# State-space stage with its loads issued at once, a transposed input and output, tables scaled first

## The chip, the cores and the metric

The kernel runs on all 8 cores of one Trainium2 chip, as one launch. A core has TensorE (PE, with its weight loads shown as PEld), VectorE (DVE), ScalarE (ACT), GpSimd (POOL) and SyncE (SP, which issues every DMA here). The metric is the device time of the slowest core in microseconds (us); lower is better.

## What is computed (the reference, cut)

Eight parts follow each other, each added to a residual stream `x` of shape (2, 1024, 128). Only the first is touched by nearly the whole change:

```python
x = x + state_space(layernorm(x))        # "mamba", the stage of this study
x = x + ffn_transformer(layernorm(x))    # rotary local attention, two layers
x = x + causal_attention(layernorm(x))
x = x + ffn_transformer(layernorm(x))
x = x + rope_attention(layernorm(x))     # 16 heads of 8
x = x + sign_linear(layernorm(x))
x = x + multi_head_attention(layernorm(x))   # 16 heads of 64, relative bias
x = x + sign_linear(layernorm(x))

def state_space(x):
    x_inner, z = split(x @ W_in)
    xc = silu(causal_conv4(x_inner) + conv_b)
    dt = softplus(xc @ W_dt + b_dt); Bm = xc @ W_B; Cm = xc @ W_C
    state_t = exp(-dt_t) * state_{t-1} + (dt_t * xc_t) outer B_t
    y_t = state_t . C_t
    return ((y + D * xc) * silu(z)) @ W_out
```

## The kernel before, in words

**Division.** Four cores share one batch entry. Each of them computes the first six parts for all 1024 positions, redundantly; in the last two parts each has its own 256 queries (`xq`), so the output of a core is 256 x 128. The stream is held transposed, features on the 128 partitions: `xT` is [128, 1024].

**Stages and gates.** Every engine runs its own instruction list. Between stages stands a `gate`: each of PE, ACT, DVE and POOL adds one to a semaphore and waits for all four. SP waits for the same semaphore before it issues a stage's loads. The order is load, gate, `mamba`, gate, `tf` (first transformer), and so on to `linear_own`, gate, store.

**Load.** SP issues seven loads. The input comes as 8 tiles of 128 positions x 128 features (`xin`). PE turns each tile (line 241) into PSUM and DVE copies two halves to `xT` (line 248). POOL sets three small columns and then executes one drain for each of 39 semaphores that start from one (`seeded`; they belong to the third and seventh parts).

**Mamba.** SP issues its four loads (line 305: weights `m_w`, matrices `m_qmat`, masks `m_gmask`, bias `m_bdt`), then `load_late_sp` issues the transformers' weights `wl` and the first rotary table `rot` (lines 233, 234). A layer norm (PE lines 184 and 187, ACT 192, 196, 198, DVE 203) gives `nT`; PE projects it (line 317, 8 matmuls of 128x512); DVE copies one half to `m_xi` (588) and runs the four-tap convolution on it, 16 instructions, 4 for each of 4 blocks (lines 577 and 581); ACT applies SiLU. All of POOL's memsets here are of lines 518 to 520.

Then comes the *chunk part*. The 1024 positions are 8 chunks of 128, handled in NP = 4 pairs. For each pair PE makes dt, B and C (329, 337), ACT and DVE the softplus (`m_dtt`) and dt*x (`m_dtx`), PE and ACT two exponentials `m_ea` (347, 471), POOL `m_xe` (526) and a masked product `m_gm` (563; DVE has another), PE the chunk's contribution to the state in PSUM bank 5 (`states`, 356), and DVE carries the state from chunk to chunk (`carry`, lines 622 and 626, `m_hst`).

Last is the *scan part*: 4 pairs x 8 levels = 32 steps k. A step is a matmul of cumulated dt (`decay`, line 400), its exponential on ACT (514, `m_ev`), `m_xv` = exponential x dt*x on POOL (546), PE's matmul with masks or state (441), a multiplication on DVE (681) and an accumulation on DVE (659, or 655 at level 0). Decays run two steps ahead through PSUM banks 5, 6 and 7. In the third pair (m = 2), POOL also scales the first rotary table by the q and k scales, 8 instructions of 128x512 (line 556), two after each of the first four `m_xv`. After each pair PE turns the sum (418), DVE adds the skip (666) and POOL gates (536); PE projects half of the result at step 22 and the other at the end (408), and DVE adds it to `xT` (672).

**Store.** After the last gate PE turns `xq` (line 2167), DVE copies it (2172) and SP stores it (2177).

**The half-width value tiles.** In `multi` (the seventh part) the values' tile is declared as `("vc", [P, 2, NT, 2, DH if self.own else P])`, 64 columns for each head where the core has its own queries. That line reads the same before and after the change.

## Time and profile before

| what | value |
|---|---|
| median of 3 runs | 1123.3 us (1121.51 to 1124.03) |
| the profiled execution's own time | 1123.98 us |
| its span, slowest core (5) | 1122.2 us |
| spans of the eight cores | 1111.5 to 1122.2 us |
| mean granted TensorE clock, by core | 0.937 to 0.946 |
| busy in the span: PE, DVE, ACT, POOL | 83%, 54%, 50%, 16% |

The span runs from the first to the last instruction of one core; the execution's time is 1.8 us more. Busy shares are averages over eight unlike stages, so the change has to be read from the stretches that it touches: 0 to 169 us (load and mamba) and the last 4 us (store). Below, "granted clock" is the share of TensorE's full 2.4 GHz that the chip granted; 0.50 is 1.2 GHz.

### The profile page before, as it was taken

To read this page: it belongs to the slowest core of one execution; us is meant where nothing else is said; L and a number is where in the kernel's file an instruction comes from. 1 tells how busy PE (TensorE), PEld (TensorE's weight loads), DVE (VectorE), ACT (ScalarE), POOL (GpSimd) and SP (SyncE) were. 2 spreads that over 40 slices of the span, in tenths; PEclk is the share of its full clock that TensorE was granted. 3 is DMA by queue.
4 is the path that set the end of the run, shared out by engine and by line. 5 is a ranking of instruction groups with operands and counts; after the bars stand their busy time and mean duration, and the time that the engine had idled before them with its cause. 6 is when DMAs were issued, how large, how long until landed. Compare 5 with 4: busy or idle time off the path is not lost. (4 is left out here: it accounts for less than half of the span.)

```text
span 1122.2 us, 14915 instructions; the slowest of 8 cores (1111.5 to 1122.2 us)
## 1 busy us (share of the span) xinstructions
PE 930.9 (83%) x5689; PEld 452.7 (40%) x5689; DVE 608.3 (54%) x893; ACT 566.2 (50%) x801; POOL 175.6 (16%) x171
## 2 busy tenths in 40 slices
PE   4579776799988667779899766999999996699996
PEld 2335442444444233334444323732222222466664
DVE  0576674465665232557656432978888803544341
ACT  2432215677766324666777321057667673345541
POOL 1045944000000220000000020000000004043442
PEclk8888988999999989899999988999999999799998
DMA  6300006143240000331323026600000002200000
GB/s 183 112 1 1 0 1 155 39 95 75 54 95 21 14 1 12 90 93 38 90 57 77 1 65 127 99 1 1 1 1 1 1 1 86 44 1 2 1 1 8
DMA packets 20889, 48.97 MB, mean 44 GB/s; under 512 B 5465, under 2 KB 12049, under 8 KB 19473
## 3 DMA queue, kind: packets, MB, share of 16 engines
q1 hardware_dynamic: 20818, 48.01, 18.0%
q8 instruction: 46, 0.75, 0.3%
q14 instruction: 25, 0.20, 0.1%
HBM read 21.46 MB, written 1.72 MB: 21 GB/s over the span
## 5 line engine op out<-in xcount | busy, mean ns | idle before, releaser
L2123 DVE TENSOR_REDUCE ra_mx<-ps 128x1 f32<-128x512 f32 x256 | 162.0, 685 | 47.8 <-PE ps L1966 47.6
L2068 ACT ACTIVATE ra_pt<-ps 128x1024 f32<-128x1024 f32 x128 | 123.8, 1023 | 42.8 <-PE ps L1983 42.7
L1966 PE MATMUL ps<-ra_ks,ra_qs 72*128 72x512 bf16 x256 | 90.6, 385 | 9.5 <-DMA ra_ks<-parts 8.7
L1143 DVE TENSOR_TENSOR ab<-ps,rot 128x1024 f32<-128x1024 f32 x32 | 39.2, 1224 | 79.7 <-ACT sq L1051 55.8
L1983 PE MATMUL ps<-ra_qs,ra_ks 73*128 73x512 bf16 x256 | 75.6, 380 | 4.7 <-ACT ra_pt L2068 4.5
L882 PE MATMUL ps<-hA,wl 128*128 128x512 f32 x128 | 64.1, 624 | 7.2 <-DVE nT L203 6.4
L1996 PE MATMUL ps<-ra_pt,ra_vc 128*32 128x512 f32 x512 | 68.2, 605 | 0.6 <-ACT ra_pt L2068 0.6
L1394 POOL TENSOR_TENSOR cm_acc<-cm_acc,cm_pt 128x64 f32<-128x64 f32 (+3 forms) x64 | 50.7, 792 | 96.4 <-ACT cm_pt L1594 95.2
L1065 ACT ACTIVATE pt<-ps 128x1024 f32<-128x1024 f32 x32 | 32.8, 1025 | 51.4 <-PE ps L905 51.0
L1594 ACT ACTIVATE cm_pt<-ps 128x64 f32<-128x64 f32 (+3 forms) x64 | 26.2, 410 | 58.0 <-PE ps L1465 57.8
L968 PE MATMUL ps<-xcf,wl 128*128 128x512 f32 x96 | 47.7, 639 | 7.0 <-DVE xcf L1190 5.7
L1457 PE MATMUL ps<-cm_qm,cm_kk 128*128 128x32 f32 (+7 forms) x256 | 48.9, 315 | 4.3 <-DVE cm_bm L1723 4.0
L1161 DVE SCALAR_TENSOR_TENSOR qk<-ps,ab 128x1024 f32<-128x1024 f32 x32 | 39.2, 1225 | 20.7 <-ACT ps L1060 18.1
L1966 PEld LDWEIGHTS ps<-ra_ks,ra_qs 72*128 72x128 bf16 x256 | 21.0, 97 | 72.5 <-DVE ra_mx L2123 36.0
L892 PE MATMUL ps<-sq,headw 64*64 64x512 f32 x256 | 36.6, 643 | 16.2 <-ACT pt L1065 16.2
L1151 DVE TENSOR_TENSOR ab<-xw,rot 128x1024 f32<-128x1024 f32 x32 | 39.1, 1223 | 18.6 <-DMA xw<-xs 18.4
L1046 ACT ACTIVATE xs<-ps 128x1024 f32<-128x1024 f32 x32 | 32.8, 1024 | 32.1 <-PE ps L882 32.1
L1457 PEld LDWEIGHTS ps<-cm_qm,cm_kk 128*128 128x128 f32 x256 | 40.3, 195 | 16.9 <-issue 8.7
L514 ACT ACTIVATE m_ev<-ps 128x512 f32<-128x512 f32 x32 | 19.1, 597 | 55.1 <-PE ps L400 55.1
L1938 PE MATMUL ps<-ra_wo,ident 128*128 128x256 f32 (+1 forms) x132 | 46.4, 459 | 0.0
L192 ACT ACTIVATE lns<-ps 128x512 f32<-128x512 f32 (+1 forms) x15 | 8.7, 583 | 72.0 <-PE ps L184 72.0
L928 PEld LDWEIGHTS ps<-vs,pt 128*64 128x64 f32 x512 | 34.1, 144 | 27.0 <-issue 27.0
(271 smaller groups left out, 1824.7 us busy)
## 6 DMA issues: line engine op xcount, KB each, us to landing
xw<-xs SPq DMA_DIRECT2D x128, 128.0 KB, 2.3
vs<-va SPq DMA_DIRECT2D x24, 260.0 KB, 3.2
rot<-in_rot SPq DMA_DIRECT2D x2, 2048.0 KB, 17.4
wl<-in_wl SPq DMA_DIRECT2D x2, 1606.5 KB, 16.1
ra_qs<-parts SPq DMA_DIRECT2D x12, 192.0 KB
vs<-va SPq DMA_DIRECT2D x12, 130.0 KB, 3.5
parts<-ra_pc SPq DMA_DIRECT2D x6, 256.0 KB, 2.2
cm_w<-in_cm_w SPq DMA_DIRECT2D x1, 1536.0 KB, 7.4
```

What stands on the lines that cost most here:

```text
L882: mm = pe.matmul(bank[self.PROJ + j], wl[:, self.layer(u), w:w + P], hA[:, self.layer(u), u % NG * GW:(u % NG + 1) * GW], start=True, stop ...
L968: mm = pe.matmul(bank[b + x], wl[:, self.layer(u), w:w + P], xcf[:, :], start=True, stop=True)
L1143: v.tensor_tensor(ab[:, 0, :, :], ps[:, self.PROJ:self.PROJ + 2, :], rotl[l][:, 0, :, g * GW:(g + 1) * GW], ALU.mult).then_inc(self.rot_do ...
L1161: v.scalar_tensor_tensor(qk[:, q:kept + 1:kept - q, :], ps[:, self.NORM:self.NORM + 2, :], 1e12, ab[:, 0, :, :], ALU.min, ALU.mult).then_i ...
L1394: p.tensor_tensor(acc[:, :, q0:q1], acc[:, :, q0:q1], pt, ALU.add).then_inc(self.acc_done, 1)
L1457: mm = pe.matmul(bank[e % 2][:, c0:c0 + q1 - q0], self.kk[:, n % 2, h, j * P:(j + 1) * P], self.qm[:, n % 2, h, q0:q1], start=h == 0, stop ...
L1938: pe.matmul(bank[6][:, 0:width], ident[:, :], self.wo[:, :, :].rearrange("p u f -> p (u f)")[:, 0:width], start=True, stop=True)
L1966: pe.matmul(bank[b], self.qs[0:self.TERMS, u, h, q0:q0 + P], self.ks[0:self.TERMS, u, h, a * GW:(a + 1) * GW], start=True, stop=True)\
L1983: mm = pe.matmul(bank[h], self.ks[0:self.TERMS + 1, u, h, j * P:(j + 1) * P], self.qs[0:self.TERMS + 1, u, h, half * GW:(half + 1) * GW], ...
L1996: mm = pe.matmul(bank[6][32 * h:32 * h + 32, :], self.vc[:, u, j, h, :], self.pt[:, e % 4, h % 2, :], start=j == 0, stop=j == TB - 1, skip ...
L2068: a.activation(self.pt[:, e % 4, :, :], ps[:, 2 * pair:2 * pair + 2, :], ACT.Exp, scale=float(RD) ** -0.5)\
L2123: v.tensor_reduce(self.mx2[:, z % 2, k:k + 1], bank[self.at("row", r)], AX_X, ALU.max).then_inc(self.max_done, 1)
```

## The change

The input arrives transposed from the host, and each core's output leaves transposed. SP issues all loads of load and mamba, and the transformers' weights and first table, in one list before the first gate, in a new order. PE's transposes and DVE's copies at both ends are gone; instead PE runs two matmuls on zeros (`m_bct`) ahead of the layer norm. Waits on the loads are split (`centre_loaded`, `in_loaded`, `w_loaded`, `loaded`, `table_loaded`, `wl_loaded`). POOL's drains move behind mamba; the table's scaling moves from the scan to the start of mamba. `m_ea` has four buffers for two, `m_xi` shares its memory with `m_xv` and `m_tv` (together `m_xt`), the last pair's unused second state matmul goes, decays 0 and 1 no longer wait for the last carry, and that carry and decay 2 come after step 0.

```diff
         def load_sp(sp):
+            sp.dma_start(centrew[:, :], ins["centrew"]).then_inc(centre_loaded, 16)
+            sp.dma_start(meanw[:, :], ins["meanw"]).then_inc(centre_loaded, 16)
+            for g in range(NG):
+                sp.dma_start(group(xT, g), ins["x"][:, g * GW:(g + 1) * GW]).then_inc(in_loaded, 16)
+            sp.dma_start(mamba.wm[:, :], ins["wm"]).then_inc(mamba.w_loaded, 16)
             sp.dma_start(ident[:, :], ins["ident"]).then_inc(const_loaded, 16)
-            sp.dma_start(xin[:, :, :], ins["x"].rearrange("b (t p) f -> p (b t) f", p=P)).then_inc(in_loaded, 16)
...
+            sp.dma_start(wl[:, 0, :], ins["wl"][0]).then_inc(table_loaded, 16)
+            sp.dma_start(rotl[0][:, :, :, :], ins["rot"]).then_inc(table_loaded, 16)
+            sp.dma_start(wl[:, 1, :], ins["wl"][1]).then_inc(wl_loaded, 16)
...
         def load_pool(p):
+            p.memset(mamba.bct[:, :, :, :], 0.0).then_inc(mamba.pads_set, 1)
...
+        def seed_pool(p):
+
             for s in seeded:
                 p.drain().then_inc(s, 1)
...
             def pe(self, pe):
+                pe.wait_ge(self.pads_set, 1)
+                for k in range(2):
+                    pe.matmul(bank[3], self.bct[:, 0, 0, :], self.bct[:, 0:2, :, :], start=True, stop=True)
+                pe.wait_ge(centre_loaded, 32)
+                pe.wait_ge(in_loaded, 16 * NG)
                 ln_x.pe(pe, LN_CALLS["mamba"])
-                pe.wait_ge(self.loaded, 64)
+                pe.wait_ge(self.w_loaded, 16)
...
+                pe.wait_ge(const_loaded, 64)
+                pe.wait_ge(self.loaded, 48)
...
-                    for b in range(2):
+                    for b in range(2 if m < self.NP - 1 else 1):
...
-                    if k == 0:
+                    if k < 2:
+                        pe.wait_ge(self.e_ready, self.ENDS - 1 + k)
+                    elif k == 2:
                         pe.wait_ge(self.h_done, 2 * (TB - 1))
...
-                    if k + 2 < steps:
+                    if 0 < k < steps - 2:
                         decay(k + 2)
...
+                    if k == 0:
+                        decay(2)
...
                 def end_decay(m, k):
-                    if k == 0:
-                        need(a, self.x_ready, m - 1)
-                    else:
-                        need(a, self.h_done, 4 * (m - 1))
...
             def pool(self, p):
-                p.memset(self.bct[:, :, :, :], 0.0).then_inc(self.pads_set, 1)
                 p.memset(self.hst[:, :, :], 0.0).then_inc(self.pads_set, 1)
-                p.wait_ge(self.loaded, 64)
+                p.wait_ge(table_loaded, 32)
+                for kind in range(2):
+                    for j in range(2):
+                        i = WL_V + V_QK + 2 * kind + j
+                        for g in range(NG):
+                            t = rotl[0][:, kind, j, g * GW:(g + 1) * GW]
+                            p.tensor_scalar(t, t, wl[:, 0, i:i + 1], None, ALU.mult).then_inc(tables_ready, 1)
+                p.wait_ge(self.loaded, 48)
...
+                    if k == 0:
+                        carry(self.NP - 1)
                     if k >= 1:
                         accumulate(k - 1)
...
-        def store_pe(pe):
-            for t in range(SQ // P):
-                mm = pe.transpose(bank[0][:, t * P:(t + 1) * P], xq[:, t * P:(t + 1) * P], ident[:, :])
-            mm.then_inc(oxpose_ready, 1)
...
-            sp.wait_ge(oxpose_used, 1)
-            sp.dma_start(out.rearrange("(t p) f -> p t f", p=P), yout[:, :, :]).then_inc(stored, 16)
+            sp.dma_start(out, xq[:, :]).then_inc(stored, 16)
...
+                if stage is mamba:
+                    seed_pool(eng)
                 gate(eng)
```

SP's list at the start of the program, before. The shape behind a name is the tile's partitions x f32 elements (a bf16 tile for `identb`).

```order
L222 DMA ident<-in_ident 128x128
L223 DMA xin<-in_x 128x8x128
L224 DMA identb<-in_identb 128x128
...
L228 DMA own<-in_own 128x4
L305 DMA m_w<-in_wm 128x1548
L305 DMA m_qmat<-in_qmat 128x1280
L305 DMA m_gmask<-in_gmask 128x1024
L305 DMA m_bdt<-in_b_dt 128x256
L233 DMA wl<-in_wl 128x3213 x2
L234 DMA rot_49<-in_rot 128x4096
```

The same list in the change.

```order
L221 DMA centrew<-in_centrew 128x128
L222 DMA meanw<-in_meanw 128x128
L224 DMA xT<-in_x 128x512 x2
L225 DMA m_w<-in_wm 128x1548
L226 DMA ident<-in_ident 128x128
...
L230 DMA m_bdt<-in_b_dt 128x256
L231 DMA m_qmat<-in_qmat 128x1280
L232 DMA m_gmask<-in_gmask 128x1024
L233 DMA wl<-in_wl 128x3213
L234 DMA rot_49<-in_rot 128x4096
L235 DMA wl<-in_wl 128x3213
```

The input and the layer norm's two matrices now lead, `m_w` follows, and the table comes ahead of the second half of `wl`; no gate stands within the list any more.

POOL's list in the scan part of the third pair, before.

```order
L546 TENSOR_TENSOR m_xv<-m_ev,m_dtx 128x512 x2
L556 TENSOR_SCALAR rot_49<-rot_49,wl 128x512 x2
L546 TENSOR_TENSOR m_xv<-m_ev,m_dtx 128x512
L556 TENSOR_SCALAR rot_49<-rot_49,wl 128x512 x2
L546 TENSOR_TENSOR m_xv<-m_ev,m_dtx 128x512
```

POOL's list at the start of mamba in the change, up to the chunk part's first product.

```order
L516 MEMSET m_xt 128x2x3
L517 MEMSET m_hst 128x2048
L524 ISA
L524 TENSOR_SCALAR rot_49<-rot_49,wl 128x512 x8
L530 TENSOR_TENSOR m_xe<-m_ea,m_dtx 128x512
L558 TENSOR_TENSOR m_gm<-m_gmask,m_gs 128x896
```

All eight scalings now stand between the memset of `m_hst` and the first `m_xe`.

DVE's list where the chunk part meets the scan, before.

```order
L622 TENSOR_TENSOR m_ht<-m_hst,m_ea 64x256
L626 TENSOR_TENSOR m_hst<-m_ht,ps 64x256
L681 TENSOR_TENSOR m_tv<-m_ev,ps 128x512 x2
L655 SCALAR_TENSOR_TENSOR m_uu<-m_dtx,m_diag,m_tv 128x256 x2
L681 TENSOR_TENSOR m_tv<-m_ev,ps 128x512
```

The same place in the change.

```order
L675 TENSOR_TENSOR m_xt<-m_ev,ps 128x512
L616 TENSOR_TENSOR m_ht<-m_hst,m_ea 64x256
L620 TENSOR_TENSOR m_hst<-m_ht,ps 64x256
L675 TENSOR_TENSOR m_xt<-m_ev,ps 128x512
L649 SCALAR_TENSOR_TENSOR m_uu<-m_dtx,m_diag,m_xt 128x256 x2
```

The last carry has moved behind the first multiplication of the scan.

## Rows read from the trace of the kernel before

**Rows 1.** The page's chain that ended last, shares by engine.

```profile
PE 30%; DVE 7%; ACT 4%; DMA 3%; issue 2%; SPq 1%; POOLq 0%; POOL 0%; DVEq 0%; ACTq 0%
```

**Rows 2.** Timeline of 0 to 46 us: start, length, engine, line, idle before.

```profile
8.25 1.97 PE L241 MATMUL ps<-ident,xin 128*128 128x128 f32 x8 [8.25 <-DMA own<-in_own]
...
11.03 3.78 PE L184 MATMUL ps<-xT,centrew 128*128 128x512 f32 x4 [0.81 <-DVEq L153]
...
11.07 1.80 POOL L519 MEMSET m_bct<- 128x2048 f32 x1
...
17.93 0.69 DVE L203 TENSOR_TENSOR nT<-ps,lns 128x512 f32<-128x512 f32 x1 [6.98 <-ACT lns L198]
...
23.17 8.75 PE L317 MATMUL ps<-nT,m_w 128*128 128x512 f32 x16 [5.88 <-DMA m_bdt<-in_b_dt]
...
42.43 2.33 DVE L581 SCALAR_TENSOR_TENSOR m_xc<-m_xi,m_w,m_xc 128x512 f32<-128x512 f32 x3
```

**Rows 3.** Timeline of core 4, the same part: layer norm.

```profile
10.12 3.37 PE L184 MATMUL ps<-xT,centrew 128*128 128x512 f32 x4 [0.81 <-DVEq L153]
...
15.84 0.69 DVE L203 TENSOR_TENSOR nT<-ps,lns 128x512 f32<-128x512 f32 x1 [5.81 <-ACT lns L198]
```

**Rows 4.** DMA issues of 0 to 60 us: KB each, median us to landing.

```profile
rot<-in_rot SPq DMA_DIRECT2D x1, 2048.0 KB, 23.9
m_w<-in_wm SPq DMA_DIRECT2D x1, 774.0 KB, 7.1
...
xin<-in_x SPq DMA_DIRECT2D x1, 512.0 KB, 6.2
```

**Rows 5.** The instructions on `rot`: durations in ns, first and last start.

```profile
L556 POOL TENSOR_SCALAR rot<-rot,wl x8: 1557/1557/1728, 120.1 to 134.7; 128x512 f32<-128x512 f32 x8
...
L234 SPq DMA_DIRECT2D rot<-in_rot x1: 640/640/640, 15.4 to 15.4; - x1
```

**Rows 6.** Timeline of the chunk part, to the scan's first decays.

```profile
56.06 1.27 POOL L526 TENSOR_TENSOR m_xe<-m_ea,m_dtx 128x512 f32<-128x512 f32 x1 [41.44 <-ACT m_ea L471]
...
74.92 2.92 POOL L563 TENSOR_TENSOR m_gm<-m_gmask,m_gs 128x896 f32<-128x896 f32 x1
75.83 2.29 DVE L622 TENSOR_TENSOR m_ht<-m_hst,m_ea 64x256 f32<-64x256 f32 x1
...
85.55 5.49 PE L400 MATMUL ps<-m_dtt,m_qmat 128*128 128x512 f32 x6 [0.58 <-DVE m_hst L626]
```

**Rows 7.** Timeline of the scan: level 0 of pairs 1 to 3, and pair 2.

```profile
104.84 1.03 PE L441 MATMUL ps<-m_hst,m_bct 128*128 128x256 f32 x4
...
120.31 1.03 PE L441 MATMUL ps<-m_hst,m_bct 128*128 128x256 f32 x4
...
128.87 3.10 POOL L556 TENSOR_SCALAR rot<-rot,wl 128x512 f32<-128x512 f32 x2
...
130.72 0.92 DVE L659 TENSOR_TENSOR m_uu<-m_uu,m_tv 128x512 f32<-128x512 f32 x1
...
144.57 1.03 PE L441 MATMUL ps<-m_hst,m_bct 128*128 128x256 f32 x4
```

**Rows 8.** Waits of 120.3 to 144.5 us: total, times, longest.

```profile
PE ps L441 <- POOL m_xv L546: 7.2, 4, 2.3
```

**Rows 9.** Line 659 from 85 to 170 us: min, median, max ns.

```profile
L659 DVE TENSOR_TENSOR m_uu<-m_uu,m_tv x28: 677/1023/2551, 96.2 to 160.7; 128x512 f32<-128x512 f32 x28
```

**Rows 10.** Timeline around mamba's last gate, and of the store.

```profile
163.20 1.40 POOL L536 TENSOR_TENSOR m_zs<-m_zs,m_ee 128x256 f32<-128x256 f32 x2 [5.07 <-DVE m_ee L666]
...
168.48 0.69 DVE L672 TENSOR_TENSOR xT<-xT,ps 128x512 f32<-128x512 f32 x1 [4.96 <-PE ps L408]
...
169.27 3.78 PE L184 MATMUL ps<-xT,centrew 128*128 128x512 f32 x4 [0.83 <-DVEq L153]
...
1118.18 0.43 DVE L1789 TENSOR_TENSOR xq<-xq,sq_t 128x256 f32<-128x256 f32 x1
...
1119.99 0.39 SPq L2177 DMA_DIRECT2D y<-yout  x1
```

More of the change, by code:

```diff
@@ L135, in build @@
         wl_loaded = plain_sem("wl_loaded")
+        table_loaded = plain_sem("table_loaded")
         tables_ready = plain_sem("tables_ready")
@@ L245, in load_dve @@
-        def load_dve(v):
-            for g in range(NG):
-                v.wait_ge(xpose_ready, g + 1)
-                v.tensor_copy(group(xT, g), bank[g][:, :])
+            sp.dma_start(mamba.bdt[:, :], ins["b_dt"].partition_broadcast(P)).then_inc(mamba.loaded, 16)
+            sp.dma_start(mamba.qmat[:, :, :], ins["qmat"]).then_inc(mamba.loaded, 16)
+            sp.dma_start(mamba.gmask[:, :, :], ins["gmask"]).then_inc(mamba.loaded, 16)
+            sp.dma_start(wl[:, 0, :], ins["wl"][0]).then_inc(table_loaded, 16)
@@ L302, in sp @@
             def sp(self, sp):
-                for dst, src in ((self.wm[:, :], ins["wm"]), (self.qmat[:, :, :], ins["qmat"]),
-                                 (self.gmask[:, :, :], ins["gmask"]), (self.bdt[:, :], ins["b_dt"].partition_broadcast(P))):
-                    sp.dma_start(dst, src).then_inc(self.loaded, 16)
+                pass
             def wide(self, m):
@@ L629, in dve @@
                 v.wait_ge(self.pads_set, 3)
-                for i in range(self.NP + 3):
+                for i in range(self.NP + 2):
                     if i < self.NP:
@@ L2193, in _ @@
                 stage.sp(sp, *call)
-                if stage is mamba:
-                    load_late_sp(sp)
             sp.wait_ge(stage_done, 4 * (n + 1))
@@ L2311, in pack @@
     f = lambda n: np.asarray(a[n])
-    out = {"x": f("L0_attn_a_x"), "b_dt": f("L0_attn_a_b_dt")}
+    out = {"b_dt": f("L0_attn_a_b_dt")}
     dbc = np.concatenate([f("L0_attn_a_W_dt"), f("L0_attn_a_W_B"), f("L0_attn_a_W_C")], 1)
@@ L2367 @@
     x = np.asarray(inputs["L0_attn_a_x"])
-    cores = [{**shared, "x": np.ascontiguousarray(x[c // QUARTERS][None]), **core_constants(c % QUARTERS)} for c in range(CORES)]
+    cores = [{**shared, "x": np.ascontiguousarray(x[c // QUARTERS].T), **core_constants(c % QUARTERS)} for c in range(CORES)]
     ins = {n: nc.dram_tensor("in_" + n, a.shape, mybir.dt.from_np(a.dtype), kind="ExternalInput").ap()
            for n, a in cores[0].items()}
-    out = nc.dram_tensor("y", (SQ, P), F32, kind="ExternalOutput").ap()
+    out = nc.dram_tensor("y", (P, SQ), F32, kind="ExternalOutput").ap()
     build(nc, ins, out)
@@ L2374 @@
                                    core_ids=list(range(CORES))).results
-    y = np.stack([results[c]["y"] for c in range(CORES)]).reshape(x.shape[0], QUARTERS, SQ, P)
-    return np.ascontiguousarray(y.transpose(0, 2, 1, 3)).reshape(x.shape)
+    y = np.stack([results[c]["y"] for c in range(CORES)]).reshape(x.shape[0], QUARTERS, P, SQ)
+    return np.ascontiguousarray(y.transpose(0, 3, 1, 2)).reshape(x.shape)
 def core_constants(r):
```

88 lines of the change are left out of this document (28 added, 60 removed).

## The prediction

> **What bounds the kernel now.** I read the page's chain first: most of the span goes through PE and its engines' hand-overs, and only 3% through DMA [rows 1]. That is an average over eight stages, seven of which the change leaves alone, so I went to the timeline of the two stretches that it touches. The reader should look in each for the wait that ends last.
>
> In the load, PE first works at 8.25 us, when the last constant has landed; the layer norm starts at 11.03, after transposes, copies and a gate; its first half is done at 17.93 + 0.69 = 18.62, but the projection waits until 23.17 for the last of the four loads that were issued only behind the gate [rows 2]. So two DMA waits and one gate are in line, and they end in the projection, 23.17 + 8.75 = 31.92. From there DVE's convolution sets the pace, to 42.43 + 2.33 = 44.76 [rows 2].
>
> In the scan, level 0 of pair 1 starts at 104.84, of pair 2 at 120.31, of pair 3 at 144.57 [rows 7]: 15.47 us for one pair and 24.26 for the next, which differs by the table's scaling on POOL (and by one projection). The list of waits of that stretch names it: PE's matmul stood 7.2 us for POOL's `m_xv` [rows 8]. In the store, SP issues at 1119.99 what DVE had finished at 1118.18 + 0.43 = 1118.61 [rows 10].
>
> **The change, part by part.** All sums are on core 5, the slowest, whose execution took 1123.98 us.
>
> *(a) Start.* The first gate now needs no input. POOL's memset of `m_bct` takes 1.80 [rows 2] and begins where its small memsets did, at about 0.8, so the gate opens near 2.8. PE then runs two matmuls of 128x512 on zeros. Two such matmuls take 3.78, the last 0.2 of it a modelled tail (line 184) [rows 2]; this ends near 6.4. The input must have landed by then. Its two halves are the third and fourth DMA; an issue takes up to 0.64 [rows 5], so the last goes out by 2.6. The old input, 512 KB, took 6.2 from issue to landing [rows 4], with 4 KB in eight pieces per partition; an equally slow one would land at 8.8, one at the rate of the whole list (below) at 0.8 + 640/258 = 3.3 plus its latency. I take 6.4, PE's own time; each us that it comes later costs one.
>
> From the layer norm's start to its first half of `nT` were 18.62 - 11.03 = 7.6 us on core 5, and on core 4 15.84 + 0.69 - 10.12 = 6.4, where the matmuls grew fast earlier (3.37 for 3.78) [rows 2, 3]. With 3.6 us of matmuls directly ahead I expect core 4's case and a little more, 6.0; bounds 5.2 (all eight passes at the fast 0.43) and 7.6. The projection then starts at 12.4. Its weights, the eighth DMA before, are the fifth now: issued near 3.0 and with the old 7.1 us [rows 4] there at 10.1. The projection's 16 passes took 8.75, about four of them at 0.86 and the rest at 0.43 [rows 2]; without the idle 5.9 us ahead of it all are fast: 7.0. End at 19.4 against 31.92: **12.5 us earlier**, bounds 9.5 and 13.5.
>
> *(b) The table's scaling at the start.* Eight instructions of 1.557 [rows 5] are 12.5 us on POOL, which had 41.44 us idle ahead of its first `m_xe` at 56.06 [rows 6]. They wait for the table. Before, the list from `m_w` to `rot` was 7315 KB (from the tiles' shapes) and landed 28.3 us after the gate at 11.0 (15.4 + 23.9 = 39.3 [rows 4, 5]): 258 KB/us. Now 6479 KB stand up to and with `rot`, from 0.7 us on: landing near 25.8. The scaling runs from 25.8 to about 38.3, or 41 if DVE holds it up. The first `m_xe` is due at 56.06 - 12.5 + 2 = 45.6, so POOL is free in time; the cover is gone if `rot` lands after 33.
>
> It does lie beside the convolution, which would end at 44.76 - 12.5 = 32.3: the last 6.5 us of it, some seven instructions with two SBUF inputs at 0.78. Beside a scaling, DVE's accumulation (also two SBUF inputs) took 0.92 for 0.677 alone [rows 7, 9]. Seven times 0.24 is 1.7; back to back they meet more often: **2.0 us later**. Bounds: 0, and full blocking. A carry of DVE that met POOL's masked product took 2.29 where its kind needs 0.41, and ended just behind it (74.92 + 2.92 = 77.84; 75.83 + 2.29 = 78.12) [rows 6]. If every such convolution instruction waited so for a whole scaling, it would be 7 x 1.56 = 10.9. I stay near the 0.92 since it is the same POOL instruction.
>
> The Trainium skill's page "SBUF — State Buffer", section "SBUF: two separate sides", says that a DVE instruction with two SBUF inputs and a GpSimd instruction that reads SBUF take turns at an exclusive lock, and that the loser blocks for the whole instruction. The carry at 75.83 agrees with it, the accumulation at 130.72, inside a scaling from 128.87 to 131.97, does not; by the page alone the sum would lose the 10.9.
>
> *(c) Where the chunk part meets the scan.* Decays 0 and 1 no longer wait for the last carry, and one state matmul is gone. Before, three decays stood in a row ahead of the first output matmul, from 85.55 for 5.49 us at half clock [rows 6], 1.83 each. Now two do; but decay 2, and all of PE behind it, waits for step 0 on DVE, then two carries of 0.41, perhaps behind a POOL product of 1.27. Upper gain: one decay and half a us of state matmuls, 2.3; upper loss 2.0. The four buffers of `m_ea` free ACT, but PE and DVE there wait for the carries themselves. I take **0.5 us gained**.
>
> *(d) The scan's third pair.* 24.26 - 15.47 = 8.8 is the most that leaving out the scaling can give; the pair also holds the first output projection, four passes of 0.43, which in part hides behind POOL's gating. So between 7.1 and 8.8: **7.9 us gained**, a little above the 7.2 that PE waited.
>
> *(e) The 39 drains* move to behind POOL's last gating, 163.20 + 1.40 = 164.60, with the gate's last arrival at 168.48 + 0.69 = 169.17 [rows 10]: 4.6 us of cover. No row shows a drain alone. PE started 0.1 after DVE's last work at that gate, a drain and a semaphore each way [rows 10], so at most 0.1 each, 3.9 in all. **0**; without that reading the bound is that all were over by 11.03: 0.26 each, 10.2, hence 5.6 on the path.
>
> *(f) Store.* From DVE's end 1118.61 a gate of 0.1 is left ahead of SP's issue: 1119.99 - 1118.7 = **1.3 us gained**. The value tiles of the last attention are the same text before and after: 0.
>
> Sum: -12.5 + 2.0 - 0.5 - 7.9 + 0 - 1.3 = -20.2. The profiled execution would take 1103.8; it lies 0.7 above the median, so the median comes to 1103.1.
>
> **The rivals.**
>
> *Full blocking.* The convolution is held for a whole scaling each time. For it: the carry of 2.29 [rows 6]. Against it: 0.92 [rows 7]. Time: 1103.1 - 2.0 + 10.9 = 1112; half-way cases lie between. 14%. This is also where the page's lock rule leads, by the mechanism of the row at 75.83.
>
> *The start stays half as slow.* Input at 8.8, or zeros that do not bring the clock up, or the drains in the gate: each costs 1.5 to 5.6, together typically 4: 1107. For it: the layer norm differs by 1.2 between two cores now. 12%.
>
> *POOL becomes the bound (slower).* The table lands late, POOL's list cannot pass it, and `m_xe`, `m_gm` and all behind wait. One us is lost for each that `rot` lands behind 33. It eats the whole gain when the scaling ends at 45.6 + 20.2, so with `rot` at 53: the queue at 123 KB/us, under half of the 258 above. Landing at 60 would give 1130. For it: everything now shares one list from the first instruction. Against it: the same queue carried more bytes faster. 2%.
>
> *More than that.* The table lands after the convolution (32), no contention, and (d) at its upper end: 1103.1 - 2.0 - 0.9 - 1 = 1099, or down to 1096 with (a) at its bound. 10%.
>
> **How the numbers follow.** The forecast, a gain of 16 to 24 us, has 62%, with its own range 1099 to 1107. With the rivals' chances the range of 8 in 10 reaches from 1097 to 1111, leaving out most of full blocking and the slow case. What a measurement of this kernel can tell from no change is about 0.2%, 2.2 us: faster 0.97, within it 0.01, slower 0.02.
>
> **What would show it.** In the profile after: projection from about 12.4 to 19.4; eight scalings from near 26 and the convolution's instructions longer only beside them; last of them at 34; level 0 of pairs 2 and 3 about 16.4 apart; a first `m_xe` with no scaling directly ahead; one gate between DVE's last instruction and the store. The prediction is wrong if convolution instructions of over 2 us stand beside scalings, if a scaling ends directly ahead of `m_xe`, if the scan's first output matmul (85.55 + 5.49 = 91.0 before) starts later than 81, or if PE's first matmuls after mamba's gate wait for POOL.

## The result and the profile after

The changed kernel took 1108.7 us (median of four runs, 1106.7 to 1114.4) against 1123.7 of the kernel before (median of four; 1123.3 over the three that the prediction started from): a ratio of 0.987, with a 95% interval of 0.983 to 0.991. It is faster by 1.3%, 14.6 to 15.0 us where 20.2 were forecast. The highest of its runs is the profiled one; in it cores 0 and 1 ran part of the first transformer at a lower granted clock, as a pair of cores does somewhere in many runs of every kernel here, so the experiments are judged by the lengths of stages that hold no such stretch, and their ratios have wide intervals.

The cores of the changed kernel's profiled execution (span and mean granted TensorE clock):

```profile
core 0: 1112.6 us, clock 0.922
core 1: 1111.5 us, clock 0.923
...
core 4: 1102.6 us, clock 0.940
core 5: 1097.9 us, clock 0.947
```

And the windows over the first transformer on cores 0 and 5 (length, busy us of PE, PEld, DVE, ACT and POOL with counts, then granted clock, DMA share, GB/s):

```profile
152.50:383.90 231.40, 200.96 (x1489) 96.31 (x1505) 120.26 (x144) 139.29 (x174) 13.07 (x10) 0.83 0.28 65
```

```profile
152.30:369.50 217.20, 179.50 (x1504) 85.72 (x1504) 119.96 (x144) 139.05 (x174) 13.08 (x9) 0.97 0.29 69
```

The same work at 0.83 and at 0.97 of the clock differs by 14.2 us in length, and PE's busy time grows with it. Everything else in the profile after is read on core 5, the core of the prediction's sum.

Timeline of core 5, the start (start, length, engine, line, what it waited for):

```profile
2.75 3.43 PE L307 MATMUL ps<-m_bct 128*128 128x512 f32 x4 [2.75 <-POOLq L154]
7.49 1.95 PE L185 MATMUL ps<-xT,centrew 128*128 128x512 f32 x4 [1.32 <-DMA xT<-in_x]
9.34 1.98 PE L188 MATMUL ps<-lns,meanw 128*128 128x512 f32 x4
...
12.80 7.10 PE L315 MATMUL ps<-nT,m_w 128*128 128x512 f32 x16 [1.47 <-DVE nT L204]
...
26.04 13.49 POOL L524 TENSOR_SCALAR rot<-rot,wl 128x512 f32<-128x512 f32 x8 [21.40 <-DMA rot<-in_rot]
...
31.64 2.93 DVE L576 SCALAR_TENSOR_TENSOR m_xc<-m_xt,m_w,m_xc 128x512 f32<-128x512 f32 x3
```

This answers to [rows 2]. The layer norm starts at 7.49, when the input has landed; the projection, 23.17 to 31.92 before, now runs from 12.80 to 19.90, and it waits for VectorE's layer norm, no longer for a transfer. The convolution ends at 34.57 (44.76 before). The scalings run from 26.04 to 39.53, ahead of the first `m_xe`, which waits for ScalarE and not for them:

```profile
45.70 1.27 POOL L530 TENSOR_TENSOR m_xe<-m_ea,m_dtx 128x512 f32<-128x512 f32 x1 [6.17 <-ACT m_ea L469]
```

Timeline of core 5 where the chunk part meets the scan, against the last row of [rows 6]:

```profile
73.68 3.78 PE L400 MATMUL ps<-m_dtt,m_qmat 128*128 128x512 f32 x4
77.25 1.08 PE L441 MATMUL ps<-m_hst,m_bct 128*128 128x256 f32 x4
...
78.98 0.74 DVE L616 TENSOR_TENSOR m_ht<-m_hst,m_ea 64x256 f32<-64x256 f32 x1
79.75 0.41 DVE L620 TENSOR_TENSOR m_hst<-m_ht,ps 64x256 f32<-64x256 f32 x1
...
80.22 3.27 PE L400 MATMUL ps<-m_dtt,m_qmat 128*128 128x512 f32 x4 [1.88 <-DVE m_hst L620]
...
83.28 1.48 PE L441 MATMUL ps<-m_xt,m_gm 128*128 128x256 f32 x4
```

Two decays instead of three stand ahead of the first output. But the second output comes at 83.28, 6.0 us after the first: decay 2 waits for the last carry, which stands behind step 0 on VectorE, and the second output stands behind decays 2 and 3.

Level 0 of pairs 1 to 3, against [rows 7], and the store, against [rows 10]:

```profile
95.79 1.03 PE L441 MATMUL ps<-m_hst,m_bct 128*128 128x256 f32 x4
...
111.24 1.03 PE L441 MATMUL ps<-m_hst,m_bct 128*128 128x256 f32 x4
...
127.59 1.03 PE L441 MATMUL ps<-m_hst,m_bct 128*128 128x256 f32 x4
```

```profile
1095.31 0.43 DVE L1786 TENSOR_TENSOR xq<-xq,sq_t 128x256 f32<-128x256 f32 x1
...
1095.79 0.34 SPq L2161 DMA_DIRECT2D y<-xq  x1
```

Pair 2 takes 16.35 us (24.26 before), and 0.05 us lie between VectorE's end and the store's issue (1.38 before).

**Where the time went, over all cores.** The table gives mean starts over the eight cores of a profile, in us, for every kernel of this study. "Projection" is the start of its last matmul, from the start of the execution; the other columns are lengths, up to the next mark: the convolution's end, the first `m_xe`, the first output matmul of the scan, level 0 of pairs 1, 2 and 3, and the first matmul behind mamba's gate. "After the projection" is their sum.

| kernel | projection | conv | to `m_xe` | to output | pair 0 | pair 1 | pair 2 | rest | after the projection |
|---|---|---|---|---|---|---|---|---|---|
| before | 30.2 | 13.4 | 10.8 | 34.8 | 13.9 | 15.5 | 25.4 | 24.9 | 138.6 |
| before_again | 29.7 | 13.4 | 10.2 | 34.7 | 13.9 | 15.5 | 25.6 | 24.7 | 138.0 |
| changed | 19.8 | 14.8 | 11.2 | 32.1 | 17.5 | 16.3 | 16.3 | 24.8 | 133.0 |
| after_again | 20.6 | 14.9 | 11.4 | 32.2 | 17.7 | 16.2 | 16.3 | 24.8 | 133.5 |
| old_handover | 19.7 | 14.8 | 11.2 | 34.6 | 14.0 | 15.4 | 16.4 | 24.5 | 130.9 |
| carry_back | 19.7 | 14.8 | 11.3 | 32.3 | 14.8 | 17.5 | 17.2 | 24.8 | 132.7 |
| bank3 | 19.4 | 14.6 | 11.2 | 33.3 | 14.3 | 16.5 | 16.5 | 24.8 | 131.1 |
| bank3_c0 | 20.2 | 14.8 | 11.3 | 33.1 | 13.8 | 15.5 | 16.4 | 24.7 | 129.6 |
| bank3_early | 19.8 | 14.7 | 11.2 | 33.0 | 13.8 | 15.5 | 16.3 | 24.7 | 129.2 |
| no_scaling | 20.0 | 13.4 | 9.8 | 32.0 | 17.9 | 16.0 | 16.3 | 24.8 | 130.2 |
| scale_in_scan | 21.0 | 13.4 | 9.9 | 32.0 | 17.9 | 16.0 | 25.9 | 24.7 | 139.8 |
| act_scaling | 20.1 | 13.4 | 14.0 | 32.9 | 13.7 | 15.5 | 16.4 | 24.7 | 130.6 |
| no_warm | 21.1 | 15.0 | 11.4 | 32.3 | 17.9 | 16.0 | 16.3 | 24.8 | 133.7 |
| delay16 | 19.3 | 14.6 | 11.1 | 32.2 | 17.9 | 16.0 | 16.4 | 40.6 | 148.8 |

With two profiles of each kernel, the change moved the projection by -9.8, convolution and way to `m_xe` by +2.2, the hand-over (to output, pairs 0 and 1) by +1.9, pair 2 by -9.2: -14.9 at mamba's gate. Behind it the store gave -1.4, and the second transformer, which the change does not touch, took +1.9. That is -14.4, beside the 14.6 to 15.0 of the medians. The other stages kept their mean lengths within 0.5 us, where no core had a low stretch in them.

### The profile page after: what moved, and what is told of

It is laid out like the page before. It is cut to its first block and busy times, and to the rows that moved or that the text cites. A ratio compares the mean times of both kernels' runs of the same rounds, so it can differ in the third digit from the quotient of the medians.

```text
span 1112.6 us, 14855 instructions; the slowest of 8 cores (1095.7 to 1112.6 us)
## 1 busy us (share of the span) xinstructions
PE 939.0 (84%) x5640; PEld 456.6 (41%) x5681; DVE 607.6 (55%) x890; ACT 566.1 (51%) x801; POOL 177.8 (16%) x171
## 3 DMA queue, kind: packets, MB, share of 16 engines
q1 hardware_dynamic: 19938, 48.01, 18.3%
HBM read 21.46 MB, written 1.72 MB: 21 GB/s over the span
## 5 line engine op out<-in xcount | busy, mean ns | idle before, releaser
L879 PE MATMUL ps<-hA,wl 128*128 128x512 f32 x128 | 70.3, 676 | 6.8 <-DVE nT L204 6.4
L889 PE MATMUL ps<-sq,headw 64*64 64x512 f32 x256 | 40.4, 704 | 17.4 <-ACT pt L1062 17.4
L925 PEld LDWEIGHTS ps<-vs,pt 128*64 128x64 f32 x512 | 36.9, 154 | 30.3 <-issue 30.3
L1454 PEld LDWEIGHTS ps<-cm_qm,cm_kk 128*128 128x128 f32 x256 | 40.0, 193 | 16.9 <-issue 8.7
L1055 ACT ACTIVATE ps<-ps,cols 128x1024 f32<-128x1024 f32 x32 | 34.8, 1088 | 22.6 <-PE ps L889 22.5
```

The lines of the kernel that those rows point to most:

```text
L879: mm = pe.matmul(bank[self.PROJ + j], wl[:, self.layer(u), w:w + P], hA[:, self.layer(u), u % NG * GW:(u % NG + 1) * GW], start=True, stop ...
L889: mm = pe.matmul(bank[self.NORM + j][to, :], headw[r, :], sq[r, j, :], start=True, stop=True)
L1454: mm = pe.matmul(bank[e % 2][:, c0:c0 + q1 - q0], self.kk[:, n % 2, h, j * P:(j + 1) * P], self.qm[:, n % 2, h, q0:q1], start=h == 0, stop ...
```

## The experiments

### The changed kernel again, and three other hand-overs

The first run is the changed kernel itself (after_again).

> The changed kernel itself once more, as the yardstick for the kernels beside it. Its profiled execution of 1114.4 us had cores 0 and 1 at a granted clock of 0.81 from about 166 to 325 us, which its other runs (1106.7 to 1109.5) can't have had in that length. Expected: 1107 to 1109 us in the timed runs; the first transformer 216 to 219 us on every core in a profile without that stretch. If the stretch belongs to the change, it is there again on some core of the new profile, and the first transformer is again some 13 us longer there.

Ratio 0.981, interval 0.974 to 0.987. The low stretch was not in the first transformer this time (217.7 us) but in the second, on cores 4 and 5, which ended at 1121 while the others ended between 1098.5 and 1105.1. So it does not belong to a place of the changed kernel, and the kernel before had it too. Of the timed runs only the lowest, 1108.5, lay in the expected 1107 to 1109; the kernel before took 1135.5 and more beside it. Each length up to mamba's gate is that of the first profile within 1 us.

**carry_back** puts the last carry back into VectorE's chunk loop:

```diff
-                for i in range(self.NP + 2):
+                for i in range(self.NP + 3):
...
-                    if k == 0:
-                        carry(self.NP - 1)
```

> The changed kernel with the last carry back at the end of VectorE's chunk loop, ahead of the scan's first product; TensorE's third decay stays behind the first output. Theory one, that the shortfall is in the hand-over (the stretch from the first output matmul of the scan to the ninth is 17.5 us instead of 14.0, because outputs 1 to 3 wait for a VectorE that does the last carry first and for a decay that waits for that carry): that stretch falls to 14 to 15.5 us, the first output comes at most 2 us later, and the kernel takes 1.5 to 3 us less than the changed one, about 1105.5 to 1107. Theory two, that the hand-over is worth what was forecast (0.5 us won) and the shortfall lies in the start of the slowest core and in the granted clock: the kernel takes 0 to 2 us more than the changed one.

Ratio 0.987 (0.983 to 0.992). Pair 0 fell from 17.6 to 14.8, as theory one said, but pairs 1 and 2 grew to 17.5 and 17.2, which neither theory had: 132.7 in all, 0.6 less than the changed kernel (the interval of the ratio is too wide to tell that from the time). Level 0 of pairs 0 to 3 on core 0:

```profile
79.81 1.21 PE L441 MATMUL ps<-m_hst,m_bct 128*128 128x256 f32 x4
...
94.62 1.03 PE L441 MATMUL ps<-m_hst,m_bct 128*128 128x256 f32 x4
...
112.08 1.91 PE L441 MATMUL ps<-m_hst,m_bct 128*128 128x256 f32 x4
...
129.54 1.03 PE L441 MATMUL ps<-m_hst,m_bct 128*128 128x256 f32 x4
```

**old_handover** goes further: carry in the chunk loop, decay 0 in the state bank, three decays ahead of the first output.

```diff
-            RING = (6, 7, 5)
+            RING = (5, 6, 7)
...
-                    if k < 2:
-                        pe.wait_ge(self.e_ready, self.ENDS - 1 + k)
-                    elif k == 2:
+                    if k == 0:
                         pe.wait_ge(self.h_done, 2 * (TB - 1))
+                    elif k < 3:
+                        pe.wait_ge(self.e_ready, self.ENDS)
...
-                    if 0 < k < steps - 2:
+                    if k < steps - 2:
...
-                    if k == 0:
-                        decay(2)
...
```

> The changed kernel with the whole hand-over from chunks to scan as it was before the change: last carry in the chunk loop, the first decay in the state bank behind that carry, all three decays ahead of the first output. Theory one (the new hand-over costs about 2 us net): 1106 to 1107 us, the stretch from the first to the ninth output matmul back at 14 us and the first output some 1.5 to 2.5 us later after the convolution. Theory two (the new hand-over wins 0.5 us): 1108.5 to 1109.5 us.

Ratio 0.987 (0.983 to 0.990). The gate comes 130.9 us after the projection, 2.3 less than in the changed kernel (133.0 and 133.5), with the first output 2.5 later and pair 0 3.6 shorter. Theory one, by the stage; the interval of the ratio is too wide to tell it. On core 0 the three decays stand in a row again and nothing waits behind them:

```profile
75.41 5.49 PE L400 MATMUL ps<-m_dtt,m_qmat 128*128 128x512 f32 x6 [1.04 <-DVE m_hst L618]
80.69 1.44 PE L441 MATMUL ps<-m_hst,m_bct 128*128 128x256 f32 x4
81.97 1.02 PE L400 MATMUL ps<-m_dtt,m_qmat 128*128 128x512 f32 x2
82.83 1.03 PE L441 MATMUL ps<-m_xt,m_gm 128*128 128x256 f32 x4
```

**bank3** keeps the early decays 0 and 1 and gives decay 2 a PSUM bank that is free until the second pair:

```diff
-                    elif k == 2:
+                    elif k > 2:
+                        pe.wait_ge(self.e_ready, self.ENDS + k - 2)
+                    if k == 5:
                         pe.wait_ge(self.h_done, 2 * (TB - 1))
-                    else:
-                        pe.wait_ge(self.e_ready, self.ENDS + k - 2)
-                    pe.matmul(bank[self.RING[k % 3]], self.qmat[:, Q_IN if l == 0 else l - 1, :], self.dtt[:, 2 * m:2 * m + 2, :],
+                    pe.matmul(bank[3 if k == 2 else self.RING[k % 3]], self.qmat[:, Q_IN if l == 0 else l - 1, :], self.dtt[:, 2 * m:2 * m + 2, :],
...
-                    if 0 < k < steps - 2:
+                    if k < steps - 2:
                         decay(k + 2)
...
-                    if k == 0:
-                        decay(2)
...
-                    if k == 0:
+                    if k == 1:
                         carry(self.NP - 1)
```

> The changed kernel with the third decay in a PSUM bank of its own (the one that the turned output uses later), so that it needs no carry and stands ahead of the first output again, and with the last carry on VectorE behind the second product instead of the first. Theory one (the gap of 4.8 to 6.0 us between the first and the second output matmul is the decay's wait for the carry and the carry ahead of it): the gap falls to 2 to 3 us, the stretch to the ninth output to 14.5 to 16 us, and the kernel takes 1.5 to 3.5 us less than the changed one. Theory two (VectorE has that work to do wherever it stands, so only its place moves): the gap moves to the third output, the stretch stays at 17 us, the time at that of the changed kernel within 0.5 us.

Ratio 0.971 (0.968 to 0.975), more than the stage's 2.2 us can give; its four lowest runs took 1104.4 to 1110.2. In the stage, pair 0 takes 14.3 on every core, theory one, a little below its range. Pair 1 takes 15.5 us on five cores and 18.1 to 18.3 on three. The two are seen side by side in VectorE's rows (start, length), core 0 and then core 2:

```profile
91.84 1.72 DVE L651 TENSOR_TENSOR m_uu<-m_uu,m_xt 128x512 f32<-128x512 f32 x1
93.48 0.67 DVE L673 TENSOR_TENSOR m_xt<-m_ev,ps 128x512 f32<-128x512 f32 x1
94.08 1.21 DVE L651 TENSOR_TENSOR m_uu<-m_uu,m_xt 128x512 f32<-128x512 f32 x1
```

```profile
92.36 0.69 DVE L673 TENSOR_TENSOR m_xt<-m_ev,ps 128x512 f32<-128x512 f32 x1 [0.32 <-PE ps L441]
92.97 1.02 DVE L651 TENSOR_TENSOR m_uu<-m_uu,m_xt 128x512 f32<-128x512 f32 x1
```

and in GpSimd's product of each, core 0 and core 2:

```profile
91.74 1.27 POOL L548 TENSOR_TENSOR m_xt<-m_ev,m_dtx 128x512 f32<-128x512 f32 x1 [2.17 <-ACT m_ev L510]
```

```profile
92.17 1.27 POOL L548 TENSOR_TENSOR m_xt<-m_ev,m_dtx 128x512 f32<-128x512 f32 x1 [1.87 <-ACT m_ev L510]
```

The accumulation that starts 0.10 us after the product takes 1.72, the one that starts 0.80 after it takes 1.02, and one without a product beside it 0.68, as before the change [rows 9]. Both end 0.55 us behind the product's end (93.01 and 93.44). So it is held until GpSimd is done. Here the row and the lock rule of the Trainium skill (page "SBUF — State Buffer", section "SBUF: two separate sides") agree; beside a scaling they did not [rows 7].

From step to step the two orders cost the same: the next products start at 93.46, 95.19 and 96.91 on core 0 and at 93.89, 95.62 and 97.34 on core 2, 1.72 us apart on both. The slower order loses its time where the turned output of the pair before is gated, since VectorE comes later to the `m_ee` that GpSimd waits for. GpSimd's rows, core 0 and core 2:

```profile
104.50 1.41 POOL L538 TENSOR_TENSOR m_zs<-m_zs,m_ee 128x256 f32<-128x256 f32 x2 [2.22 <-DVE m_ee L658]
```

```profile
103.51 1.42 POOL L538 TENSOR_TENSOR m_zs<-m_zs,m_ee 128x256 f32<-128x256 f32 x2 [1.02 <-DVE m_ee L658]
```

That is 1.2 us, most of the step from 15.5 to 16.9 that the changed kernel has on some cores. Core 0 of bank3 loses 1.5 more behind that, where GpSimd waits 2.56 for ScalarE's `m_ev` instead of 1.08; why is open.

### Is it the entry that sets the rhythm?

**bank3_c0** is bank3 with the carry behind the first product, **bank3_early** with the carry in the chunk loop.

> The third decay in a PSUM bank of its own and ahead of the first output, the last carry behind VectorE's first product. What the earlier traces show: in the scan one of two rhythms holds for a pair of chunks, 15.5 us, or 16.9 to 18.3 us, by whether VectorE's accumulation begins 0.1 us or 0.8 us after the start of a GpSimd product, since it ends 0.55 us after that product's end either way. Theory one (the entry into the scan decides the rhythm): the first pair takes 14 to 15 us as with the carry behind the second product, and the second pair takes the same rhythm on all cores, either one; the gate that ends the stage comes 130 to 131 us after the projection's last matmul where the rhythm is the fast one and 132.5 to 134 where it is the slow one (133.4 in the changed kernel). Theory two (the rhythm is chance, core by core): the second pair is 15.5 us on some cores and over 16.9 on others again. In both the wait for the carry is gone, so the kernel is 0.5 to 3 us below the changed one on undisturbed cores.

> The third decay in a PSUM bank of its own and ahead of the first output, the last carry back in VectorE's chunk loop: nothing of the scan's start waits for the carry any more, and the carry itself costs VectorE about 1 us ahead of the scan. Theory one: first pair 14 us, first output no later than 7.5 us after the last scaled input (6.8 in the changed kernel, 9.5 with the old hand-over on most cores), gate 130 to 131 us after the projection, 2.5 to 3.5 us less than in the changed kernel. Theory two (as the changed kernel with only its carry moved back showed: first pair 14.8, second and third 17.5): the slow rhythm holds in the next pairs, and the gate comes at 132 to 134 us, no gain.

Ratios 0.982 (0.964 to 0.999) and 0.984 (0.966 to 1.002). In both, pair 0 takes 13.8 and pair 1 15.5 on all eight cores: theory one of each, with pair 0 and the gate slightly below its figures. In carry_back pair 1 took 16.9 or more on all eight cores, in bank3 on three. So the entry sets the order, though the runs do not show by what rule. The gate comes 129.6 and 129.2 after the projection, 3.7 and 4.1 less than in the changed kernel. Core 0 of bank3_early, three decays and then an output after every decay:

```profile
75.39 4.82 PE L400 MATMUL ps<-m_dtt,m_qmat 128*128 128x512 f32 x6
80.04 1.03 PE L441 MATMUL ps<-m_hst,m_bct 128*128 128x256 f32 x4
80.91 1.02 PE L400 MATMUL ps<-m_dtt,m_qmat 128*128 128x512 f32 x2
```

Their lowest runs took 1106.2 and 1108.4 us. Counted from the projection, these have the shortest stage of all versions, 4 us below the changed kernel and 9 below the one before; by the time of the whole kernel that is not shown.

### The table's scaling: left out, back in the scan, on ScalarE

**no_scaling** scales one column in place of the table, **scale_in_scan** puts the loop back between the products of pair 2:

```diff
-                for kind in range(2):
-                    for j in range(2):
-                        i = WL_V + V_QK + 2 * kind + j
-                        for g in range(NG):
-                            t = rotl[0][:, kind, j, g * GW:(g + 1) * GW]
-                            p.tensor_scalar(t, t, wl[:, 0, i:i + 1], None, ALU.mult).then_inc(tables_ready, 1)
+                t = rotl[0][:, 0, 0, 0:1]
+                p.tensor_scalar(t, t, wl[:, 0, WL_V + V_QK:WL_V + V_QK + 1], None, ALU.mult).then_inc(tables_ready, 8)
```

> The changed kernel without the eight scalings of the table beside the convolution (one column alone is still scaled, so the second transformer's queries and keys are not weighted, and the output differs). Theory one (GpSimd's scalings lengthen VectorE's convolution): the convolution ends 13.4 us after the projection's last matmul as before the change, instead of 14.0 to 15.7, and the gate comes 1 to 2 us earlier after it. Theory two (it was the loads that landed beside it, or the convolution has its length anyway): it stays at 14.5 to 15.5 us. Theory three (the convolution gains, but GpSimd's next work is not waiting for it): the first scaled input comes no earlier.

> The changed kernel with the scaling of the table back in the scan's third pair and everything else as changed. Theory one (the terms add: 7.9 to 8.9 us in the third pair, 1.5 us at the convolution): the third pair takes 24.3 to 26 us instead of 16.4, the convolution 13.4, and the gate comes 6.5 to 7.5 us later after the projection's end, some 140.5 us; the kernel 6.5 to 7.5 us over the changed one. Theory two (the third pair would have taken longer anyway, or its gain is given back in the other pairs): less than 5 us later.

Without the scaling (no interval; only two runs) the convolution takes 13.4 on every core, theory one, and a second gain follows: the first `m_xe` comes 9.8 us behind it instead of 11.3. The first pair's projections show why (core 0 of the changed kernel, then of no_scaling):

```profile
36.98 4.44 PE L337 MATMUL ps<-m_w,m_xc 128*128 128x384 f32 x8
```

```profile
35.70 2.75 PE L337 MATMUL ps<-m_w,m_xc 128*128 128x384 f32 x8
```

The same eight matmuls in 4.44 and 2.75 us: part of them at the lower of the two clock levels in the changed kernel, where PE comes to them later. So the scaling at the start costs 3.0 us (133.2 against 130.2), half in VectorE's instructions and half in PE's clock. That the clock fell because of the later start is the reading of these rows, not shown by itself: the kernel before, with a convolution of 13.4, had the longer way of 11.4 on seven of its sixteen cores too.

Back in the scan (ratio 0.996, 0.988 to 1.005) it costs 9.6 us, theory one: pair 2 takes 25.9 us instead of 16.3, and the gate comes at 139.8 after the projection, 6.6 later than in the changed kernel. Level 0 of pairs 2 and 3 on core 0:

```profile
111.21 1.03 PE L441 MATMUL ps<-m_hst,m_bct 128*128 128x256 f32 x4
...
137.15 1.03 PE L441 MATMUL ps<-m_hst,m_bct 128*128 128x256 f32 x4
```

**act_scaling** is bank3_early with the eight scalings on ScalarE:

```diff
                         a.wait_ge(self.x_copied, HALVES * NG + TAPS * (HALVES * g + h + 1))
                         xc = self.xc[:, h, g * GW:(g + 1) * GW]
+                        if g == NG - 1 and h == HALVES - 1:
+                            a.wait_ge(table_loaded, 32)
+                            for n in range(4):
+                                self.scale_table(a, n)
                         a.activation(xc, xc, ACT.Silu).then_inc(self.silu_done, 1)
...
+                    if i < 2:
+                        for n in range(2):
+                            self.scale_table(a, 4 + 2 * i + n)
```

> The version that the runs point to: the third decay in a PSUM bank of its own and the last carry in VectorE's chunk loop, and the eight scalings of the table on ScalarE (four ahead of its last convolution silu, two after each of the first two chunk pairs' copies), GpSimd idle beside the convolution. Theory one (the two costs add: GpSimd beside the convolution 1.6 us and, through TensorE's clock that fell in the longer pause, 1.2 to 1.7 us in the first chunk pair; the hand-over 4 us against the changed kernel): the convolution ends 13.4 us after the projection, the first scaled input 9.8 us after that, and the stage's gate comes 126 to 127.5 us after the projection's last matmul (133.2 in the changed kernel, 129.4 with the hand-over alone); the kernel 5 to 7 us below the changed one on undisturbed cores. Theory two (ScalarE's scalings land on its own chain: the silus of the convolution and the copies of the chunks): the gate comes at 128 to 130 us, no better than the hand-over alone.

Ratio 0.983 (0.975 to 0.990), its three lowest runs 1105.9 to 1107.5 us. Theory two in substance, 0.6 above its figures: the convolution takes 13.4, but the way to the first `m_xe` 14.0 where no_scaling had 9.8, and the gate comes 130.6 after the projection, no better than with the hand-over alone. ScalarE's rows on core 0 show my mistake:

```profile
32.73 2.56 ACT L559 ACTIVATE rot<-rot,wl 128x512 f32<-128x512 f32 x4 [2.19 <-DVE m_xc L581]
35.20 0.61 ACT L465 ACTIVATE m_xc<-m_xc 128x512 f32<-128x512 f32 x1
```

The four scalings stand behind the wait for the convolution's end and not in the 2.19 us of pause ahead of it, so the last silu is 2.5 us late. The rest of the 4.2 us is not traced. What they would have cost ahead of that wait was not tried.

### The zeros, and the second transformer

**no_warm** leaves out the two matmuls of zeros (line 307).

> The changed kernel without TensorE's two matmuls of zeros ahead of the layer norm. Theory one (they bring the clock to its upper level before the layer norm and the projection): without them the projection's last matmul comes at 22 to 25 us instead of 19.4 (its matmuls 8.3 to 8.8 us instead of 6.5 to 7.1 in all, the layer norm's at half speed), and the stage's gate as much later. Theory two (the early loads are the whole gain, the clock rises by itself in the layer norm's matmuls): the projection ends within 1 us of 19.4, or earlier.

Ratio 0.994 (0.988 to 1.001); its four lowest runs took 1110.8 to 1112.5 us, beside 1105.9 to 1107.5 of act_scaling on the same chip, which has the zeros and a stage 3.1 us shorter behind them. The projection's last matmul comes at 21.1 on the mean, 20.7 to 21.8 on the cores, against 18.7 to 21.7 in all the profiles with the zeros. The layer norm's first matmuls, core 5 of no_warm, and then core 5 of after_again, which has the zeros:

```profile
7.29 3.75 PE L185 MATMUL ps<-xT,centrew 128*128 128x512 f32 x4 [7.29 <-DMA xT<-in_x]
...
14.87 7.10 PE L313 MATMUL ps<-nT,m_w 128*128 128x512 f32 x16 [1.47 <-DVE nT L204]
```

```profile
7.84 3.75 PE L185 MATMUL ps<-xT,centrew 128*128 128x512 f32 x4 [1.31 <-DMA xT<-in_x]
...
14.93 7.10 PE L315 MATMUL ps<-nT,m_w 128*128 128x512 f32 x16 [1.47 <-DVE nT L204]
```

Neither theory as stated: the projection comes later than theory two allows and earlier than theory one, and it runs at 7.1 either way. What the zeros buy is the layer norm: 1.95 instead of 3.75 for its first matmuls, about 2 us at the projection, and only on the cores where the clock has risen by then. With the zeros it was so on 56 of the 88 cores of all profiles (9 of 16 of the changed kernel's), without them on none of eight. The Trainium skill (page "TensorE: Matmul & The Clock Gate", section "Part 1: The HAM clock gate") says that the number of slow matmuls at a kernel's start differs from run to run. The rows agree: core 5 of the changed kernel took 1.95 in its first profile and 3.75 in this one.

**delay16** adds nine fills of a tile that nothing reads any more, ahead of mamba's gate:

```diff
                 gate_y(self.NP - 1)
+                for n in range(9):
+                    if n:
+                        p.wait_ge(delayed, n)
+                    p.memset(self.hst[:, :, :], 0.0).then_inc(delayed, 1)
```

> The changed kernel with nine fills of a tile that is no longer read, by GpSimd behind its last gating, ahead of the gate: the first transformer starts some 16 to 17 us later, where it started before the change. Theory one (the second transformer's 2.7 us more, and its 0.95 instead of 0.98 of the clock, come from when it runs in the power throttle's own time): it takes 213 to 216 us again (mean 214.8 before the change, 217.2 in the changed kernel), and the kernel ends 13 to 15 us after the changed one. Theory two (it comes with the changed kernel, whatever the time): it stays at 216.5 to 218.5 us, and the kernel ends 16 to 18 us later.

No interval; the two lowest runs took 1125.1 and 1125.4 us. The first transformer starts at 168.1 instead of 152.7, and the second takes 216.9 us on the mean (215.5 to 218.5). Theory two: a later start alone does not bring back the 2.7 us. The fills, on core 0:

```profile
148.12 16.71 POOL L559 MEMSET m_hst<- 128x2048 f32 x9
```

**before_again** is the kernel before once more, for one profile.

> The kernel before the change once more, for the stage that the change doesn't touch and in which 2.7 us were lost. In its first profile the second transformer took 213.1 to 216.2 us on the eight cores (mean 214.7), in the changed kernel's profiles 215.4 to 218.7 (mean 217.2), and a changed kernel that starts the stages as late as the old one stayed at 216.9. Theory one (the loss belongs to the change, through the work and pauses ahead of that stage): 213 to 216 us on all cores again, mean 214 to 215.5. Theory two (it is by when TensorE's clock steps fall in an execution, and the first profile of the old kernel was a lucky one): mean 216 to 218, as in the changed kernels. The first transformer 216 to 219 us and the table's scaling with 24.3 to 26.2 us in the third pair in both.

The second transformer took 213.1 to 218.0, mean 215.9. Neither theory as stated: over both profiles 215.3 for the kernel before and 217.2 for the changed one. Its length goes roughly with the clock of its first 54 us: 218.4 us on the mean of the 41 cores of all profiles with 0.83 or 0.84 there, 214.3 on the four with 0.94. The two ends within one profile (before_again, core 3 with 213.1 us, then core 7 with 218.0):

```profile
437.20:491.20 54.00, 39.21 (x357) 18.84 (x358) 27.24 (x32) 35.44 (x46) 0.88 (x5) 0.94 0.32 73
```

```profile
433.80:487.80 54.00, 40.00 (x328) 20.21 (x330) 25.09 (x28) 30.92 (x40) 0.87 (x5) 0.84 0.27 62
```

At 0.94 PE got through 357 matmuls, at 0.84 through 328, on the same kernel. Why the changed kernels fall more often on the low side stays open.

## Why the prediction was right, and where not

1. **The bound** was read rightly: a DMA wait ahead of the projection, GpSimd in pair 2, transposes and a second gate at the store. All three are gone in the profile after. The measured 1108.7 lies in the range of 1097 to 1111, but outside the forecast's own 1099 to 1107, and the terms that missed partly cancel. (For the rival of a larger gain the terms named give 1098 at the lowest, not 1096.) Of the rivals, full blocking and GpSimd as the bound did not come; the start that stays half as slow came on some cores, by the clock that the zeros had not raised by then. GpSimd had 6.2 us of idle time ahead of the first `m_xe`.

2. **(a) Start, -12.5 forecast.** On core 5 it came to -12.0: the projection ends at 19.90. The layer norm took less than I thought (7.49 to 12.80, 5.3 instead of 6.0), the input landed later (7.49 instead of 6.4). But the mean over the cores is -9.8. The step that failed is taking the slowest core's loss for all: before, the projection's last matmul differed by 4 us between cores (27.9 to 32.1), after by 2.3. The clock of the layer norm makes the difference between the cores after, 2 us. On core 5 the whole way to the gate came out 17.0 us shorter (169.27 to 152.3) where the terms gave 18.9, and its span fell by 24.3 (1122.2 to 1097.9), 5.6 of this in the fifth to seventh parts, whose length differs as much between cores (453.2 to 459.5 us before). But core 5 is no longer the slowest, and the kernel's time is that of the slowest.

3. **(b) Scaling beside the convolution, +2.0 forecast.** On core 5 the instructions beside it took up to 1.06 for 0.75, and the convolution 1.8 longer, 1.4 on the mean; full blocking did not happen, as the accumulation of 0.92 [rows 7] had said against the carry of 2.29 [rows 6]. What the sum did not have is the way to the first `m_xe`, 1.5 more of PE at the lower clock. Together 3.0 against a kernel without the scaling, 2.2 against the kernel before, which had part of that clock loss itself.

4. **(c) The hand-over, -0.5 forecast: wrong sign.** It cost 1.9 against the kernel before and 2.3 against its own undoing. I had both halves (one decay less ahead of the first output, PE behind decay 2 and the carry) and put the gain at up to 2.3, which came to 2.6, and the loss at up to 2.0, which came to 4.5 by the means: 3.7 in pair 0 and 0.8 in pair 1. On the one PE queue all later outputs stand behind decay 2. The 0.8 is no loss by itself: five and four of the eight cores fell into the slower turn order of GpSimd and VectorE, 16.9 for 15.5 in pair 1, but these had 16.8 in pair 0 where the others had 18.5, so the two pairs took 33.7 or 34.0 us, against 29.2 to 29.7 before.

5. **(d) Pair 2, -7.9 forecast.** On core 5 it came to -7.9 (24.26 to 16.35), on the mean to -9.2, and to -9.6 by scale_in_scan. So 8.8 was not the most that it could give: the kernel before had 24.3 on three cores, core 5 among them, and 26 on the other five, and I had read one of the three.

6. **(e) Drains, 0**: the rest of the stage behind pair 3 took 24.8 in both. **(f) Store, -1.3**: it came to -1.4. The value tiles: 0; the last attention took 164.8 us on the mean before and 164.4 after.

7. **Outside the sum**: 1.9 us in the second transformer. By mean values (a) is 2.7 short of the forecast, (c) 2.4, the second transformer 1.9, (b) 0.2, and (d) and (f) are 1.4 better: 5.8, from 20.2 to 14.4.

## What to carry to other kernels

Read a stage's gain on all cores before putting it into a sum: the slowest core's own lateness is not what the others have. Where an instruction is moved ahead of a wait, ask what else now stands behind that wait on the same queue; here a buffer of its own for one decay, with the carry back ahead of the loop, made the stage 4 us shorter. And where two engines hold each other up in a loop of a few instructions, the entry into the loop can set the order of their turns for many steps; look for its cost not in the steps alone but where a third piece of work waits for one of the two.

## What the runs showed of the hardware

VectorE's accumulation with two SBUF inputs is held until a GpSimd product of two SBUF inputs is done (it ends 0.55 us behind it whether it began 0.10 or 0.80 us into it), but beside GpSimd's scaling by a column it is only lengthened, 0.75 to 1.06 us in the convolution, while the scaling itself takes 1.71 for 1.56 us in the median (core 5). Two matmuls on zeros ahead of the layer norm brought its first four matmul passes from 3.75 to 1.95 us on 56 of 88 cores. TensorE's granted clock over the first 54 us of one and the same stage was 0.84 on one core and 0.94 on another, and that stage took 4.9 us longer on the first.
